# First attention: the last four heads' softmax sums inverted in place on VectorE

### What does this kernel compute?

```python
    q = jnp.concatenate([q_c, q_r], axis=-1)
    k = jnp.concatenate([k_c, k_r], axis=-1)
    scale = 1.0 / math.sqrt(D_K + D_HR)
    scores = jnp.einsum('bhsd,bhtd->bhst', q, k) * scale
    attn = jax.nn.softmax(scores, axis=-1)
    o = jnp.einsum('bhst,bhtd->bhsd', attn, v_c)
```

### What was edited?

The last group of four heads no longer goes through DRAM. VectorE inverts the 128 x 512 `sums` in place, in four parts of 128 columns, and the last product takes `sums` as its factor. The other 15 groups are as before; the two waits at the end of SyncE's program count one group less.

```diff
+        def is_last(x):
+
+            return isinstance(x.n, int) and x.n == NA - FOUR
...
             def fetched(x):
+                if is_last(x):
+                    return
                 wait_apart(eng, C, sums_ready, four(x) + 1)
...
             def spread_over(x):
+                if is_last(x):
+                    return
                 wait_apart(eng, C, rec_done, four(x) + 1)
...
-            eng.wait_ge(sums_fetched, NA // FOUR * 16)
-            eng.wait_ge(recs_spread, NA // FOUR * FOUR * 16)
+            eng.wait_ge(sums_fetched, (NA // FOUR - 1) * 16)
+            eng.wait_ge(recs_spread, (NA // FOUR - 1) * FOUR * 16)
...
             def reciprocals(x):
+                if is_last(x):
+                    eng.wait_ge(sums_ready, four(x) + 1)
+                    for part in range(QT):
+                        columns = slice(part * P, (part + 1) * P)
+                        eng.reciprocal(sums[:, columns], sums[:, columns]).then_inc(rec_done, 1)
+                    return
                 wait_apart(eng, C, sums_fetched, four(x) * 16 + 16)
                 eng.reciprocal(rec[:], rec[:]).then_inc(rec_done, 1)
...
             def normalised(x):
                 i = x.p // FOUR % 2
                 eng.wait_ge(o_copied, four(x) + 1)
-                wait_apart(eng, C, recs_spread, four(x) * 64 + 64)
-                eng.tensor_tensor(L.ut[:, x.turn * 2 + x.p // HA, i, :], o[i][:], spread[:], ALU.mult).then_inc(u_done, 1)
+                factor = spread
+                if is_last(x):
+                    factor = sums
+                    eng.wait_ge(rec_done, four(x) + QT)
+                else:
+                    wait_apart(eng, C, recs_spread, four(x) * 64 + 64)
+                eng.tensor_tensor(L.ut[:, x.turn * 2 + x.p // HA, i, :], o[i][:], factor[:], ALU.mult).then_inc(u_done, 1)
```

### Where does the old version spend its time?

How to read it: one execution, slowest core, us unless ns; L and a number is a source line. 1 busy time by engine, 2 the same in 40 slices (tenths; PEclk the granted TensorE clock), 3 DMA queues, 4 the chain that set the end, 5 groups by cost and what they waited for, 6 DMA issues and landing times. The chain is left out here.

```text
span 2707.1 us, 49260 instructions
## 1 busy us (share of the span) xinstructions
PE 2369.6 (88%) x15548; PEld 1781.3 (66%) x15548; DVE 1493.9 (55%) x3596; ACT 1353.2 (50%) x3222; POOL 1263.7 (47%) x1320
## 2 busy tenths in 40 slices
PE   7799996895899999399999999999979966999993
PEld 4333333663899999266666666667667846999993
DVE  6677773773455555266565665656525643555551
ACT  3577774221455555256565655566602113555551
POOL 1000000576477888433333333333305673888885
PEclk9799998997899999699999999999989987999996
DMA  3334441333687887421111111111145435777875
GB/s 102 123 122 133 128 136 60 117 139 127 170 175 167 177 172 167 87 77 53 44 56 47 50 57 44 54 54 47 57 144 184 147 126 149 168 166 179 174 167 101
DMA packets 239794, 314.48 MB, mean 116 GB/s; under 512 B 26006, under 2 KB 197610, under 8 KB 239496
## 3 DMA queue, kind: packets, MB, share of 16 engines
q1 hardware_dynamic: 173256, 206.70, 24.3%
q0 software_dynamic: 64000, 103.31, 18.2%
q10 hardware_dynamic: 2368, 2.33, 0.3%
HBM read 138.23 MB, written 157.45 MB: 109 GB/s over the span
## 5 line engine op out<-in xcount | busy, mean ns | idle before, releaser
L1574 POOL TENSOR_SCALAR hb_pr<-hb_pr,hb_rec 128x128 f32<-128x128 f32 (+3 forms) x512 | 263.9, 532 | 424.2 <-DVE hb_rec L1766 424.1
L1717 ACT ACTIVATE hb_pr<-hb_p_s,hb_nmax 128x128 f32<-128x128 f32 (+3 forms) x512 | 265.4, 525 | 221.5 <-DVE hb_nmax L1762 221.5
L1422 POOL DMA_INDIRECT token_rows<-ea_y,ea_token x160 | 260.6, 1629 | 88.7 <-issue 51.9
L1422 POOL DMA_INDIRECT token_rows<-eb_y,eb_token x160 | 261.6, 1635 | 83.9 <-issue 48.2
L795 DVE TENSOR_REDUCE ha_nmax<-ha_p_s 128x1 f32<-128x512 f32 x256 | 174.9, 690 | 87.5 <-PE ha_p_s L661 86.6
L1762 DVE TENSOR_REDUCE hb_nmax<-hb_p_s 128x2 f32<-128x256 f32 (+3 forms) x256 | 204.4, 820 | 12.2 <-PE hb_p_s L1640 5.9
L1653 PE MATMUL hb_p_t<-k_ident,hb_pr 128*128 128x128 f32 x1280 | 178.8, 279 | 28.3 <-POOL hb_pr L1574 21.0
L195 POOL TENSOR_TENSOR ma_ln_rstd<-ma_ln_var,k_mhalf 128x4 f32<-128x4 f32 x8 | 8.3, 1042 | 409.3 <-DVE ma_ln_var L179 409.2
L1653 PEld LDWEIGHTS hb_p_t<-k_ident,hb_pr 128*128 128x128 f32 x1280 | 140.9, 141 | 70.4 <-issue 31.5
L736 ACT ACTIVATE ha_pt<-ha_p_t 128x512 f32<-128x512 f32 x256 | 146.3, 598 | 68.8 <-PE ha_p_t L677 67.0
L1665 PE MATMUL hb_p_o<-hb_pt,hb_v 128*64 128x512 f32 (+3 forms) x1024 | 154.1, 444 | 0.8 <-ACT hb_pt L1735 0.8
(11 more groups left out here) (397 smaller groups left out, 6492.5 us busy)
## 6 DMA issues: line engine op xcount, KB each, us to landing
ea_w<-in_L_ffn_w SPq DMA_DIRECT2D x96, 256.0 KB
eb_w<-in_L_ffn_w SPq DMA_DIRECT2D x96, 256.0 KB
expert_in<-ha_blank SPq DMA_DIRECT2D x32, 722.5 KB, 4.6
ea_xin<-expert_in SPq DMA_DIRECT2D x32, 722.5 KB
expert_in<-hb_blank POOLq DMA_DIRECT2D x32, 722.5 KB, 4.8
eb_xin<-expert_in SPq DMA_DIRECT2D x32, 722.5 KB
heads_b_out<-hb_o SPq DMA_DIRECT2D x64, 256.0 KB, 2.0
mb_oT<-heads_b_out SPq DMA_DIRECT2D x8, 2048.0 KB, 9.2
```

The lines of the kernel that those rows point to most:

```text
L1422: eng.indirect_dma_start(T["xs"], bass.IndirectOffsetOnAxis(ap=token[x.p][:, i:i + 1], axis=0), y[x.p % 2][:, i, :], None, bounds_check=TO ...
L1574: ins = eng.tensor_scalar(pr[x.p % 2][:, h, part], pr[x.p % 2][:, h, part], rec[:, t, h:h + 1], 1.0, ALU.mult, ALU.mult)
L1717: ins = eng.activation(pr[x.p % 2][:, h, part], p_s[t % 2][:, h, 0:(t + 1) * P], ACT.Exp, bias=nmax[:, t, h:h + 1], accum_out=sums[:, t, h ...
```

### How long did it take before?

| | |
|---|---|
| device time, median of 3 | 2706.4 us (2705.98 to 2707.99) |
| the profiled execution's own time | 2708.71 us, span 2707.1 us |
| busy: TensorE, VectorE, ScalarE, GpSimd | 88%, 55%, 50%, 47% |
| mean granted TensorE clock | 0.948 |
| groups of four heads that go through DRAM | 16 |

### What was predicted before the run?

The prediction took one chain of transfers at the first attention's end to bound the kernel there: -9.60 us of waiting plus 3.57 us for reciprocals and handovers, -6.0 us in sum, giving 2700.4 us, range 2698.4 to 2702.6.

### Did it help?

New time over old: 0.998, so close to no change.

| | median | runs |
|---|---|---|
| before | 2707.11 us | 20, 2700.88 to 2712.03 |
| with the change | 2702.97 us | 20, 2692.89 to 2708.41 |
| ratio | 0.998, 95% interval 0.9971 to 0.9988 | |

A forecast was written before the change was run, and what follows sets the result against it.

The forecast's parts named there:

- The transfers as what the product waits for: End of the first attention: from last copy of the sums to last product, 9.60 us of waiting on transfers, all saved.
- The price of the reciprocals: Last group on VectorE: 155 ns fixed plus 5.6 ns a column, 3.47 us for four, about 0.1 us for handovers.
- The stage behind it: Next stage after the last product: moves earlier as it is; TensorE idles some 9 us instead of 15, same slow start.
- The slow stretch: Next stage's first matmuls after TensorE's idle stretch: granted clock of 0.50 for five microseconds, then 0.99.
- The microsecond that a quicker rise could have given: Start of the next stage: a quicker rise of TensorE's clock could give a microsecond more.
- The rival in which it gets slower: Reciprocals all by column, 7.8 us for four, and TensorE's slow stretch doubled, about 2.5 us more: 2707.1 us; slower 0.02.
- the range: Whole kernel's time: 2698.4 to 2702.6 us around the predicted 2700.4 us.
- faster by over 0.2%: Whole kernel below 2701.0 us, given a chance of 0.68; within 0.2% got 0.30.

### Why was the prediction right, and where it was off?

**The cause.** At the end of the first attention nothing but the last four heads' normalisation was left, and the next stage waited for it. Through DRAM that took 9.60 us from the end of the last copy of the sums to the product; with VectorE's four reciprocals in place it takes 3.53 us. These 6.07 us are the gain on the spot. With everything behind the first routing stage left out, the kernel went from 691.87 to 685.80 us, 6.1 us less, though the runs of each spread over 4 us. With the reciprocals run nine times over, which held the product up 21.3 us longer than before, the whole kernel took 21.4 us more than before (17.9 to 26.0): what is added or saved at this place goes to the end, within that scatter in full.

**The transfers as what the product waits for.** The forecast took the whole stretch between the copy and the product for waiting on the way through DRAM. That was right. The row of the product named the load from DRAM as its releaser before, and VectorE itself worked 0.25 us in that stretch. After, VectorE starts 0.03 us behind the copy.

**The price of the reciprocals.** A straight line through the forms of 4 and 16 columns gave 0.87 us for one reciprocal of 128 columns and 3.57 us for four with two handovers (3.47 us without them, where four times 0.87 is 3.48). Measured: 0.91 us each, 3.39 us for four since neighbours overlap, 3.53 us in all. One was priced too low and the overlap was left out; that the two errors cancelled to 0.04 us was luck. Between the forms of 16 and 128 columns the slope is (910 - 244) / 112 = 5.9 ns a column, while the product of two tensors took at most 690 / 512 = 1.3 ns. The Trainium skill, in "VectorE: DVE Perf Modes", section "First, the fixed hardware budget", says that a reciprocal runs as an iterative divide with a repeat count of 8. The traces agree that it costs several times a plain operation by column. An estimate, if each of the 8 took one cycle at the 0.96 GHz that the Trainium skill gives in the section "Specifications" of the same page, would be 8.3 ns a column and 4.3 us for 512; the measured 5.9 ns decides.

**The stage behind it.** TensorE was expected to idle some 9 us instead of 15 and then to start as slowly as before. It idled 8.80 us instead of 14.87, and the first matmuls again ran at a granted clock of 0.50. From the product to the first matmul it was 4.61 us against 4.60. The slow stretch was put at five microseconds; it lasted 5.2 us before and 6.0 us after, until 462.60 us. The microsecond that a quicker rise could have given didn't come in this pair: from the last product of the attention to the fifth group of the stage's matmuls it was 14.62 us where it had been 14.20. With everything behind the first routing stage left out, that stretch was 13.29 us with the change and 13.88 without, so these tenths go either way.

**The rival in which it gets slower.** The forecast's way to a slower kernel needed a reciprocal whose whole cost goes by column, 15.3 ns, and a slow stretch twice as long. Neither happened: 910 ns for 128 columns are 7.1 ns a column with the fixed part in it, and the slow stretch grew from 5.2 to 6.0 us.

**What was off: the range.** 2700.4 us was forecast, with 2698.4 to 2702.6 as the range; the median was 2702.97 us, 0.4 us above it. The step that failed is the width, for which the forecast gives no working. It reaches 2 us to either side, which is how far three runs before differed in all (2705.98 to 2707.99 us). Twenty runs of the kernel before spread over 11.2 us, and twenty with the change over 15.5 us. Of the 2.6 us between forecast and median, 0.7 us are the starting point, 2706.4 us by three runs and 2707.11 by twenty, and 1.9 us are the gain, 4.1 us by the medians where 6.0 was forecast. In two samples (20 runs of each kernel, then 17 before and 12 with the change) the gain was 4.1 and 8.3 us by the medians, with 3.2 to 7.9 and 4.3 to 10.3 as intervals, and 4.7 and 6.8 us by the means. So 6 us fits both, but no single sample of this size tells 4 from 6. For the same reason the chance of 0.68 for "faster by over 0.2%" was bold: that meant below 2701.0 us, which the median wasn't, and by the ratios the first sample lies at 0.2% itself, the second at 0.27%.

**Where the scatter sits.** Part of it lies ahead of the change. The last copy of the sums, with all work up to it the same, started at 447.05, 448.97 and 445.18 us in three traces with the transfers and at 447.90, 448.98, 447.27, 444.84 and 442.83 us in five without them. Single later stages moved too: the first expert stage took 382.6 and 382.6 us with the transfers, 385.1, 383.7, 383.4 and 381.3 us without. In the first two profiles the part behind the product took 2249.9 us and 2250.0 us, in a repeat 2251.5 us and with the nine turns 2245.5 us. The shorter runs tend to be those with the higher mean granted clock of TensorE: of the 32 runs with the change the five at 0.952 or 0.953 took 2692.89 to 2700.03 us, the five at 0.947 took 2704.17 to 2706.24 us. Which of the two follows from the other, and what sets these microseconds, wasn't tried.

### What carries over to other kernels?

Where a stage ends in a barrier, its last group is not hidden by anything, so a way that costs an engine more but has fewer transfers in a row can win there alone, and the groups that overlap can be left as they are. (Whether the other fifteen groups would gain or lose by it wasn't tried.) Price it from the same operation in two other widths in the profile, and follow the row of the consumer: its releaser says what it waits for. A gain of 0.2% is read from marks on either side of the change in the traces rather than from the medians of the whole. To see that it reaches the end, make it several times as large, as a delay: 21 us stood out from the scatter where 6 us hardly did.

### What did the runs show of the hardware?

- Four reciprocals of 128 x 128 one behind the other took 3.39 us, though each shows as 895 to 954 ns, 910 on average: neighbours on VectorE overlap by some 0.08 us. Nine such turns, each waiting for the one before, took 30.76 us, 0.85 us a reciprocal.
- Two transfers out to DRAM and two back (the last in four pieces), each waiting for the one before, took 9.60, 9.25 and 9.23 us in three traces, with the 0.25 us of VectorE's work among them, while the in-place way took 3.53, 3.53, 3.52 and 3.53 us in four. The transfers carry part of the scatter themselves.
